# The last image pair's covariance in a PSUM bank of its own, and trace and rstd rows as separate products

### Which function is being tuned?

```
cov   = covariance of xn over the 576 pixels           # 64 x 64 for each image
normA = trace(cov)
Y, Z  = cov / normA, I
5 times: T = 0.5 (3 I - Z Y);  Y = Y T;  Z = T Z       # Newton-Schulz
v     = mean over rows of (Y sqrt(normA))
a     = sigmoid(w2 relu(w1 v + b1) + b2)
out   = x1 + a * xn
```

### Which lines change?

- Pair 3's covariance accumulates in bank 6, the other three stay in bank 7. `remove_means` for pairs 0 to 2 comes first and raises a semaphore of its own; then the means and covariance of pair 3.
- VectorE multiplies and reduces the diagonals of three pairs, and takes pair 3's in one operation with an accumulator output.
- ScalarE copies the covariance to SBUF (`covs`) in two parts, before its first natural copy. Natural copy 1 moves behind the square root.
- VectorE computes square and share before the diagonals. The trace has a product of its own (4 columns, in the statistics bank), and the rows of rstd two products of 128 columns in banks 2 and 3. The scaling of the covariance by the row's rstd (L1232) is dropped; in its place rstd over trace is one small product, and `first_s` multiplies the copied covariance by it. The copy of the trace is dropped.
- The three `stay_busy` calls after the covariance are removed.
- TensorE's products of the first level wait for `first_s` as well, and two banks of `NS_BANK` change places.

```diff
-        NS_BANK = (2, 6, 7, 3)
+        NS_BANK = (2, 7, 6, 3)
...
+        ROW_BANK = (2, 3)
...
+        def cov_of(t):
+            return pcov[:, t] if t < T - 1 else ps[:, 6, 0:C]
...
-            for j in range(2):
-                copy_natural(j)
+            act.wait_ge(products_ok, 1)
+            nc.scalar.copy(covs[:, 0:T - 1], pcov[:, 0:T - 1]).then_inc(cov_ok, 1)
+            act.wait_ge(products_ok, 2)
+            nc.scalar.copy(covs[:, T - 1], cov_of(T - 1)).then_inc(cov_ok, 1)
+            copy_natural(0)
             act.wait_ge(gn2_vps, 1)
             nc.scalar.activation(sd3[:], pstat[:, 48:48 + T], ACT.Sqrt, bias=eps[:], scale=0.5).then_inc(gn2_sd, 1)
-            for j in range(2, 4):
+            for j in range(1, 4):
                 copy_natural(j)
...
-            for t in range(T):
-                remove_means(t)
+            for t in range(T - 1):
+                last = remove_means(t)
+            last.then_inc(first_cov_ps, 1)
+            remove_means(T - 1)
             covariance(3).then_inc(cov_ps, 1)
             natural(0)
             natural(1)
-            stay_busy(2, 2)
             pe.wait_ge(gn2_q, 1)
             mm(pstat[:, 48:48 + T], pairm[:], q3[:], start=True, stop=True).then_inc(gn2_vps, 1)
             natural(2)
             natural(3)
-            stay_busy(3, 2)
-            pe.wait_ge(rhs3_ok, 1)
-            mm(ps[:, 3, 0:T * C + T], blockones[:], rhs3[:], start=True, stop=True).then_inc(row_ps, 1)
+            pe.wait_ge(share_ok, 1)
+            mm(ptrace, blockones[:], share[:], start=True, stop=True).then_inc(trace_ps, 1)
+            for k in range(2):
+                pe.wait_ge(rhs3_ok, k + 1)
+                mm(row_pair(k), blockones[:], rhs3[:, 2 * k:2 * k + 2].rearrange("p t c -> p (t c)"), start=True,
+                   stop=True).then_inc(row_ps, 1)
             natural(4)
             natural(5)
-            stay_busy(3, 2)
...
+                    if k == 0:
+                        pe.wait_ge(first_s_ok, min(t + 2, T))
...
+            dve.wait_ge(first_cov_ps, 1)
+            v.tensor_tensor(dprod[:, 0:T - 1], pcov[:, 0:T - 1], windows(id64[:], T - 1, 0),
+                            ALU.mult).then_inc(products_ok, 1)
+            dve.wait_ge(products_ok, 1)
+            v.reduce_sum(dsum[:, 0:T - 1], dprod[:, 0:T - 1], AXX)
             dve.wait_ge(cov_ps, 1)
-            link(v.tensor_tensor(dprod[:], pcov, windows(id64[:], T, 0), ALU.mult))
-            link(v.reduce_sum(dsum[:], dprod[:], AXX))
+            v.scalar_tensor_tensor(dprod[:, T - 1], cov_of(T - 1), 1.0, id64[:], ALU.mult, ALU.mult,
+                                   accum_out=dsum[:, T - 1:T]).then_inc(products_ok, 1)
+            dve.wait_ge(products_ok, 2)
...
-            dve.wait_ge(gn2_vps, 1)
             dve.wait_ge(gn2_sd, 1)
             link(v.reciprocal(vals[:, 0], sd3[:]))
-            then(v.tensor_tensor(rhs3[:, 0:T * C].rearrange("p (t c) -> p t c", c=C), windows(id64[:], T, 0),
-                                 vals[:, 0].unsqueeze(2).broadcast_to([P, T, C]), ALU.mult))
             link(v.tensor_tensor(v3[:], vals[:, 0], vals[:, 0], ALU.mult))
-            v.tensor_tensor(rhs3[:, T * C:T * C + T], dsum[:], v3[:], ALU.mult).then_inc(rhs3_ok, 1)
-            then(v.tensor_tensor(dprod[:], pcov, vals[:, 0].unsqueeze(2).broadcast_to([P, T, C]), ALU.mult))
-            dve.wait_ge(row_ps, 1)
-            then(v.reciprocal(rtr[:], ptrace))
-            v.tensor_copy(tr[:], ptrace).then_inc(rtr_ok, 1)
-            wait()
+            v.tensor_tensor(share[:], dsum[:], v3[:], ALU.mult).then_inc(share_ok, 1)
+            for k in range(2):
+                pair = slice(2 * k, 2 * k + 2)
+                v.tensor_tensor(rhs3[:, pair], windows(id64[:], 2, 0),
+                                vals[:, 0, pair].unsqueeze(2).broadcast_to([P, 2, C]), ALU.mult).then_inc(rhs3_ok, 1)
+            dve.wait_ge(trace_ps, 1)
+            v.reciprocal(rtr[:], ptrace).then_inc(rtr_ok, 1)
+            dve.wait_ge(rtr_ok, 1)
+            link(v.tensor_tensor(srt[:], rtr[:], vals[:, 0], ALU.mult))

             def first_s(t):
-                v.scalar_tensor_tensor(S[:, t], dprod[:, t], rtr[:, t:t + 1], prow[:, t], ALU.mult,
+                dve.wait_ge(cov_ok, 1 + t // (T - 1))
+                dve.wait_ge(row_ps, t // 2 + 1)
+                v.scalar_tensor_tensor(S[:, t], covs[:, t], srt[:, t:t + 1], row_of(t), ALU.mult,
                                        ALU.mult).then_inc(first_s_ok, 1)
```

More of the change, by code:

```diff
@@ L153, in deform_conv_then_covariance_attention @@
         sd3 = sb("gn2_std", [P, T])
-        rhs3 = sb("rstd_diagonals_and_shares", [P, T * C + T])
+        rhs3 = sb("rstd_diagonals", [P, T, C])
+        share = sb("trace_shares", [P, T])
+        srt = sb("rstd_over_trace", [P, T])
+        covs = sb("cov", [P, T, C])
         vals = sb("rstd_and_mean_offset", [P, 2, T])
-        tr = sb("trace", [P, T])
         rtr = sb("one_over_trace", [P, T])
@@ L184, in deform_conv_then_covariance_attention @@
         pcov = ps[:, 7, 0:T * C].rearrange("p (t c) -> p t c", c=C)
-        prow = ps[:, 3, 0:T * C].rearrange("p (t c) -> p t c", c=C)
-        ptrace = ps[:, 3, T * C:T * C + T]
+        ptrace = pstat[:, 60:60 + T]
+        ROW_BANK = (2, 3)
         places = pstat[:, 224:224 + Q]
@@ L270, in deform_conv_then_covariance_attention @@
         dev_ok = sem("mean_deviation_ready")
+        first_cov_ps = sem("cov_of_three_pairs_in_psum")
         cov_ps = sem("cov_in_psum")
+        products_ok = sem("diagonal_products_ready")
+        cov_ok = sem("cov_in_sbuf")
+        share_ok = sem("trace_shares_ready")
+        trace_ps = sem("traces_in_psum")
         gn2_q = sem("gn2_moment_ready")
@@ L334, in level, with row_pair, row_of @@
             return ps[:, NS_BANK[t], 0:1 + C]
+        def cov_of(t):
+            return pcov[:, t] if t < T - 1 else ps[:, 6, 0:C]
+        def row_pair(k):
+            return ps[:, ROW_BANK[k], 0:2 * C]
+        def row_of(t):
+            return row_pair(t // 2)[:, C * (t % 2):C * (t % 2) + C]
         def rows(ap):
@@ L625, in copy_natural @@
                                      bias=mv1[:, j // 2, 0:1]).then_inc(nat_ok, 1)
-            for j in range(2):
-                copy_natural(j)
+            act.wait_ge(products_ok, 1)
[3 more added lines that the diff above has]
+            copy_natural(0)
             act.wait_ge(gn2_vps, 1)
             nc.scalar.activation(sd3[:], pstat[:, 48:48 + T], ACT.Sqrt, bias=eps[:], scale=0.5).then_inc(gn2_sd, 1)
-            for j in range(2, 4):
+            for j in range(1, 4):
                 copy_natural(j)
             act.wait_ge(rtr_ok, 1)
-            nc.scalar.activation(snorm[:], tr[:], ACT.Sqrt, scale=1.0 / PIX).then_inc(sn_ok, 1)
+            nc.scalar.activation(snorm[:], ptrace, ACT.Sqrt, scale=1.0 / PIX).then_inc(sn_ok, 1)
             nc.scalar.preload_act_table(ACT.Sigmoid)
@@ L785, in covariance @@
                             m = xt[:, 3 * t + k, hh, C * par:C * par + C]
-                            last = mm(pcov[C * par:C * par + C, t], m, m, start=(t == 0 and k == 0 and hh == 0),
+                            last = mm(cov_of(t)[C * par:C * par + C], m, m, start=(t == 0 and k == 0 and hh == 0),
                                       stop=(t == T - 1 and k == 2 and hh == 1))
@@ L792, in remove_means @@
                 pe.wait_ge(apart_ok, 1)
+                if t == T - 1:
+                    pe.wait_ge(xt_act, len(XT_ACT))
                 for par in range(2):
-                    mm(pcov[C * par:C * par + C, t], sapart[:, 2 * t + par], srn[:], start=False, stop=False)
+                    last = mm(cov_of(t)[C * par:C * par + C], sapart[:, 2 * t + par], srn[:], start=(t == T - 1),
+                              stop=(t == T - 2))
+                return last
             def natural(j):
```

### What did one profiled run look like?

One profiled execution on the slowest core, in us unless ns is written; L12 is line 12 of the kernel. 1 busy time (PEld: TensorE's weight loads), 2 busy tenths in 40 slices (PEclk: granted clock), 3 DMA queues, 4 the chain that ended last, 5 costly groups with the idle time before them and its releaser, 6 DMA issues.

```text
span 97.2 us, 2361 instructions
## 1 busy us (share of the span) xinstructions
PE 82.7 (85%) x873; PEld 58.1 (60%) x873; DVE 77.8 (80%) x263; ACT 64.7 (67%) x142; POOL 17.2 (18%) x41
## 2 busy tenths in 40 slices
PE   5986999999999999999980499999899999898200
PEld 4774655555555455555650299999789888776200
DVE  6659859999997999999999999999945459764410
ACT  2337289998869899878799898259122347784440
POOL 7965997000000000000000571000000000000000
PEclk9999999999999999999999957999999999999555
DMA  2584652989988586494030005000000000000066
GB/s 54 189 268 140 170 140 55 189 271 240 217 241 188 145 181 180 104 253 155 0 121 3 0 0 172 0 0 0 0 0 7 0 3 7 0 0 7 0 249 236
DMA packets 5483, 10.18 MB, mean 105 GB/s; under 512 B 1216, under 2 KB 2272, under 8 KB 5472
## 3 DMA queue, kind: packets, MB, share of 16 engines
q1 hardware_dynamic: 4784, 9.29, 34.5%
q0 software_dynamic: 528, 0.45, 1.8%
q10 hardware_dynamic: 160, 0.30, 0.9%
HBM read 1.92 MB, written 5.14 MB: 73 GB/s over the span
## 4 chain that ended last, share of the span: by engine, by line
PE 37%; DVE 37%; ACT 9%; issue 8%; DMA 3%; ACTq 1%; DVEq 0%
PE ps L708 20%; PE ps L845 5%; DVE rows_at_x L983 5%; PE ps L786 4%; ACT relu_out L615 4%; DVE rows_at_x L998 3%; DMA x_pairs<-in_x_dram 3%; PE ps L752 3%; DVE row_difference L978 3%; DVE sampled L1042 3%; DVE rows_at_x L992 3%; DVE rows_at_x L1004 2%; DVE neighbour_row L994 2%; DVE rows_at_x L1007 2%; DVE largest_abs_offset L972 2%
## 5 line engine op out<-in xcount | busy, mean ns | idle before, releaser
L708 PE MATMUL ps<-gmap,w_off_taps 128*64 128x288 f32 (+1 forms) x384 | 38.3, 414 | 0.8 <-DVE w_off_taps L952 0.8
L708 PEld LDWEIGHTS ps<-gmap,w_off_taps 128*64 128x64 f32 (+1 forms) x384 | 19.7, 133 | 18.5 <-issue 6.1
L498 ACT COPY rows_at_x<-x_differences 128x864 f32<-128x864 f32 x8 | 7.3, 916 | 2.8 <-DVE x_differences L960 2.4
L445 POOL DMA_INDIRECT slot_offset<-offset_scratch,gather_rows x1 | 2.1, 2064 | 38.1 <-DVE gather_rows L1063 38.1
L509 ACT ACTIVATE positive_offsets<-ps 128x576 f32<-128x576 f32 x8 | 5.2, 652 | 4.2 <-PE ps L708 4.2
L983 DVE COPY_PREDICATED rows_at_x<-positive_offsets,x_differences 128x864 f32<-128x864 int32 x6 | 7.1, 1180 | 0.2 <-ACT positive_offsets L509 0.2
L742 PE MATMUL ps<-ident,x_pairs 128*96 128x128 f32 x48 | 7.1, 324 | 0.0
L742 PEld LDWEIGHTS ps<-ident,x_pairs 128*96 128x96 f32 x48 | 6.9, 203 | 0.2 <-issue 0.2
L491 ACT ACTIVATE gmap<-x_pairs,gn_shift,gn_rstd 64x576 f32<-64x576 f32 x8 | 7.0, 871 | 0.1
L523 ACT ACTIVATE abs_offsets<-offsets 128x576 f32<-128x576 f32 x8 | 6.6, 823 | 0.2
L624 ACT ACTIVATE x<-ps,gn_mean_var 128x288 f32<-128x288 f32 x8 | 3.8, 501 | 3.8 <-PE ps L802 3.8
(11 more groups left out here) (211 smaller groups left out, 170.5 us busy)
## 6 DMA issues: line engine op xcount, KB each, us to landing
offset_scratch<-offsets SPq DMA_DIRECT2D x8, 288.0 KB, 3.3
hmap<-gmap SPq DMA_DIRECT2D x16, 98.0 KB, 2.7
gmap_scratch<-gmap SPq DMA_DIRECT2D x8, 196.0 KB, 3.3
gmap<-gmap SPq DMA_DIRECT2D x7, 189.0 KB, 3.3
x_pairs<-in_x_dram SPq DMA_DIRECT2D x4, 288.0 KB, 3.3
out_dram<-result SPq DMA_DIRECT2D x4, 288.0 KB, 2.6
w_off_natural<-in_L_conv_w_off_dram ACTq DMA_DIRECT2D x2, 144.0 KB, 3.7
w_natural<-in_L_conv_w_dram POOLq DMA_DIRECT2D x4, 2.0 KB, 2.4
```

Of the source, the lines that this page charges most:

```text
L498: nc.scalar.copy(rows3(hrow[:, par]), windows(dx[:, par, 0:HH, 0:W], 3, MC - 1)).then_inc(left_ok, 1)
L708: return mm(ps[out, 2 * par + chunk, 0:Q], wt[rows, slot, out], conv_window(gmap[rows, b], at, NP), start=start, stop=stop)
```

### How fast was the old version?

| | |
|---|---|
| median of 3 runs | 100.13 us |
| the profiled execution | 99.38 us |
| its span, first to last instruction | 97.2 us |
| TensorE busy | 82.7 us (85%), 873 matmuls |
| VectorE busy | 77.8 us (80%) |
| ScalarE busy | 64.7 us (67%) |
| mean granted TensorE clock | 0.946 of full speed |

### What was predicted before the run?

Bound: latency of small dependent steps between the last covariance and the first S (3.84 us). Gains 0.63, 0.05 and 0.46 less losses 0.02 and 0.16 give 0.96 us, taking the median from 100.13 to 99.17; range 98.6 to 100.3.

### Faster or slower?

New time over old: 0.9878, so faster.

The changed kernel took 98.72 us in the median of 6 executions (97.78 to 100.1), the kernel before 100.03 (99.44 to 101.27, 6 executions). The ratio is 0.9878, 95% interval 0.9828 to 0.9927. In a second comparison it was 99.04 against 99.83, ratio 0.9892 (0.9827 to 0.9956). So it is about 1.1 to 1.2% faster. Medians hold every execution, while the ratios leave out those that took over 1.5% more than the fastest of their kernel, so a ratio is not the quotient of two medians. The single execution with the profile took 100.1 us, with a span of 97.6. It is the slowest of the six, but the stretch of the change reads the same, to 0.01 us, in the four other profiled executions that hold this code unchanged (one more of the changed kernel, three with fillers elsewhere).

A forecast was written before the change was run, and what follows sets the result against it.

The forecast's parts named there:

- Last pair's diagonals: After the last covariance: one fused product and sum of 64 elements starts gn_moment at 76.76 for 77.39; gain 0.63 us.
- ScalarE in front of the square root: Two PSUM copies and one natural copy ahead of the square root cost 0 to 0.08 us, taken as 0.02.
- Square root to reciprocal: From the square root to the reciprocal, one wait less: 0.32 us for 0.37, gain 0.05 (0 to 0.08).
- Trace apart: From the rstd reciprocal to the first S: 1.46 us where it was 1.92, gain 0.46 (0.35 to 0.50).
- New waits: Added waits at first_s (0.12 us) and TensorE's first-level products (0.04): loss 0.16 (0 to 0.32).
- Sum: All terms, 0.63 - 0.02 + 0.05 + 0.46 - 0.16 = 0.96 us gained; bounds 0.5 and about 1.4.
- Rival E: Waits are free and the 0.2 us of TensorE's fillers counts: gain 1.3, 98.8 us; chance 0.06.
- Fillers: After the last covariance: removal takes out 16 matmuls; only the upper bound counts 0.2 us of first-loop-product delay.
- The clock: TensorE's granted clock more likely holds, 1.00 from 76 to 88, as pauses stay under 0.5 us.
- B: The clock falls once, before or in the loop, losing 1.0 us: 100.15, no change; chance 0.14.
- second part: The separate trace product, between the rstd reciprocal and the first S: gain 0.46 us foretold.
- D: Early reduction late, square root behind ScalarE's copies, or rows late: gain 0.5, 99.6 us; chance 0.12.

The follow-up runs named there:

- joined product: Changed kernel with one 260-column product for rows and trace, diagonals before square and share, trace copy back: 98.99 us, ratio 0.9940 to the kernel before.
- late diagonals: Changed kernel with all four covariances in bank 7 and one diagonal product and reduction after the last covariance: 99.84 us, ratio 1.0014 to the kernel before.
- mid fillers: 12 filler products added in the mid-kernel pause: to the changed kernel 98.20 us (0.9849), again 98.36; to the kernel before 99.29 (0.9972).

### Why was the prediction right?

The forecast was 99.17 us; measured were 98.72 and, again, 99.04. The range held, and so did the mechanism: every wait of the chain that was to get shorter did so, by nearly the amount foretold. How near the time came to the forecast is partly luck. Six executions scatter by 2.3 us, in good part with a fall of the clock far from the change, and the median depends on how many of them fall in which group.

- **Last pair's diagonals: right.** 0.63 foretold; 0.92 became 0.27, 0.65.
- **ScalarE in front of the square root: right.** 0.02 foretold, 0.01 measured. From gn_moment to the square root it was 0.63 and is 0.64; its two new copies and the natural copy end at 79.17, when the product does.
- **Square root to reciprocal:** 0.05 foretold, 0.37 became 0.29: 0.08.
- **Trace apart: right.** 1.46 and 0.06 for the waits foretold from the reciprocal to the first S, 1.49 measured (79.48 to 80.97), a gain of 0.43. The joined product shows the same step undone, 0.63, of which 0.20 is its additional step.
- **New waits: mis-sized.** I charged 0.10 behind the first S. Measured, from the first S to the first factor out of PSUM: 1.96 before and 1.96 after (80.31 to 82.27, 80.97 to 82.93). The extra waits of VectorE and TensorE cost nothing that shows; 0.05 was even gained later in the loop.
- **Sum:** 0.96 foretold, 1.20 in the trace; the difference is 0.10 of waits, 0.05 later in the loop and some hundredths in each step. The medians give 1.31 and 0.79, around it. Rival E named the sum best (1.3), but for half a reason: waits were free, while the 0.2 of the fillers did not count. The first loop product now starts 0.66 us after the first S, where it was 0.87 (81.18 in the earlier trace rows), and the first factor comes no earlier for it.
- **Fillers: the right sum, an incomplete view.** I took them as nearly free in the kernel before (0 to 0.2), and there the trace agrees, for the reason just given. I didn't see that in the shortened chain they would stand in front of the product of gn_moment and of the first loop product and cost 0.62. Without their removal the change would have been worth about half.
- **The clock: right, for a reason only half seen.** I gave B 0.14 because the pauses in the shortened stretch would be short. The kernel before without fillers shows that the danger was real. It took both parts to avert it: the second part alone (late diagonals) and the first alone (joined product) each have a second fall in the profiled execution. The half microsecond that I went by is no measure either. In the same trace of before the clock held at 1.00 through the pause of 4.2 us and fell a microsecond after TensorE had gone on. B's price, 1.0 (its sum is 100.17, not 100.15), was too high: in the kernel before such a fall made the stretch longer by 0.39 and 0.70. The Trainium skill's rule on transposes ("TensorE: Matmul & The Clock Gate", Part 4: PE-mode transpose) would have had the clock fall in the changed kernel too. The trace doesn't agree: with 18 transposes, 8 other matmuls and no fillers it holds at 1.00, and with the same 18 and longer pauses it falls. No run has transposes alone.
- **D** did not come: the diagonals had a cover of 0.22, the first rows 0.14 (in PSUM at 80.83, for a first S at 80.97) and the second rows 0.44; the square root had none, as ScalarE's copies end with the product.

What I did not foresee is the scatter: the executions of the changed kernel lie in two groups about 1 us apart, as much as the whole change. In the two profiled executions the fall in mid-kernel cost 0.42 and 0.73 us (22.13 and 22.44 against 21.71 with mid fillers). That the fall makes most of the scatter is shown by the two kernels with mid fillers; other losses, as the 1.27 us ahead of 48 us in one execution, occur beside it.

What stays open is the worth in time of the second part without fillers, and whether the medians with mid fillers, which give 0.1 to 0.3 us less than the trace, do so by more than scatter: the profiled executions of the changed kernel reach the first product after the pause 0.13 and 0.19 us later than that of the kernel before, far ahead of the change.

### What carries over to other kernels?

Before costing a step, list what stands in the same queue in front of its result's consumer. Fillers that were free in a long chain of waits became the wait when the chain got shorter, and in the short chain the clock held without them. So when a chain has been shortened, try its fillers again. And where executions scatter by as much as the change is worth, look at the granted clock of each: here filling a pause far from the change gave 0.5 to 0.8 us more, over half of what the change itself did.

### What did the runs show of the hardware?

- The accumulator's read of 0.08 us lies inside its product's 0.23, and 0.23 is also what a 64-element operation without accumulator takes (82.27 in the earlier trace rows). The next step starts 0.27 after the product did.
- At 1.2 GHz a product of 260 columns took 1.14 us in place of 0.70, and the 48 matmuls after the pause 7.2 us, half of it at 1.2 GHz, where 48 at the 0.11 of the earlier trace rows would be 5.3.
- The product of the trace, of 4 columns, takes 0.40 us from start to result, the same as that of gn_moment before. A second wait in front of an instruction cost 0.08 us at the reciprocal, where the last of the two was met last (0.37 against 0.29), and nothing that shows in front of the first S and the first loop products.
- The granted clock of TensorE fell at 54.4 and 54.0 us, within the pause of 4.2 us, in two profiled executions, and at 55.9, a microsecond after its end, in another.
